# Causal attention: diagonal masks moved from TensorE to GpSimd and VectorE, scores three units ahead

### Which function is being tuned?

```python
x = x + _L0_attn_ref(_layernorm(x, axis=-1), ...)
x = x + _L0_ffn_ref(_layernorm(x, axis=-1), ...)
x = x + _L1_attn_ref(_layernorm(x, axis=-1), ...)
x = x + _L1_ffn_ref(_layernorm(x, axis=-1), ...)

def _L1_attn_ref(x, wq, bq, wk, bk, wv, bv, wo, bo):
    ...
    q = (x @ wq.T + bq).reshape(Bx, Sx, H, DK).transpose(0, 2, 1, 3)
    k = (x @ wk.T + bk).reshape(Bx, Sx, H, DK).transpose(0, 2, 1, 3)
    v = (x @ wv.T + bv).reshape(Bx, Sx, H, DV).transpose(0, 2, 1, 3)
    q, k = _rope(q, k)
    scores = jnp.einsum('bhqd,bhkd->bhqk', q, k)
    causal = jnp.triu(jnp.ones((Sx, Sx), dtype=bool), k=1)
    scores = jnp.where(causal[None, None], -jnp.inf, scores)
    attn = jax.nn.softmax(scores / math.sqrt(DK), axis=-1)
    out = jnp.einsum('bhqk,bhkd->bhqd', attn, v)
    out = out.transpose(0, 2, 1, 3).reshape(Bx, Sx, H * DV)
    return out @ wo.T + bo
```

### What was edited?

The mask matmuls are taken out of `find_maxima` and `score`. In the search VectorE adds a triangle (`beyond`, 512 columns of bf16, the last 128 hold the mask) and takes the maximum in one instruction, which also writes the sum back to PSUM, for the pieces on the diagonal; other pieces keep the plain reduction. In the units on the diagonal GpSimd sets the weights beyond it to zero, behind the exponential, and the mixing and GpSimd's own sum wait for that. LAG goes from 2 to 3, which also moves the pieces in `program`.

```diff
@@ -1283,18 +1283,18 @@
     RING = 8
     BANKS = 2
     SLOTS = 4
-    LAG = 2
+    LAG = 3
     FINDS = 2
     SIDES = 3
     SCALE = float(DH) ** -0.5
+    LOWEST = -3.0e38
     STEPS = PAIRS * BLOCKS
     TOP_MOVES, REST_MOVES, AUX_MOVES = 4, 2, 2
 
     head_w = sb("head_w", [P, 2, CW])
     head_o = sb("head_o", [P, 2, E])
     rotary = sb("rotary", [P, 2, T])
-    masks = sb("masks", [P, 2 * P], BF16)
-    identity_b = sb("identity_b", [P, P], BF16)
+    beyond = sb("beyond", [P, 4 * P], BF16)
     k_both = sb("k_both", [P, 2, 2, 2, T], F32R)
     q_high = sb("q_high", [P, SLOTS, 2, QB], F32R)
     q_low = sb("q_low", [P, SLOTS, 2, QB], F32R)
...
@@ -1607,22 +1608,15 @@
             h, i, at, many = groups(t)[m]
             p, j = divmod(t, BLOCKS)
             n = found_at[piece]
-            if t == 0 and m == 0:
-                pe.wait_ge(cast, 2)
             if m == 0:
                 pe.wait_ge(rest_moved[0], 16 * REST_MOVES * (t + 1))
                 for kind in range(2):
                     pe.wait_ge(top_moved[kind], 16 * TOP_MOVES * (t + 1))
             if n >= FINDS:
                 pe.wait_ge(found_free, n - FINDS + 1)
-            diagonal = at + many == 4 * j + i + 1
             out = found[:, n % FINDS, :]
-            last = pe.matmul(out[:, 0:many * P], q_high[:, t % SLOTS, h, i * P:(i + 1) * P],
-                             k_both[:, p % 2, h, 0, at * P:(at + many) * P], start=True, stop=not diagonal)
-            if diagonal:
-                last = pe.matmul(out[:, (many - 1) * P:many * P], identity_b[:, :], masks[:, P:2 * P],
-                                 start=False, stop=True)
-            last.then_inc(found_full, 1)
+            pe.matmul(out[:, 0:many * P], q_high[:, t % SLOTS, h, i * P:(i + 1) * P],
+                      k_both[:, p % 2, h, 0, at * P:(at + many) * P], start=True, stop=True).then_inc(found_full, 1)
 
         def spread_maxima(piece):
             t = piece[1]
...
@@ -1694,15 +1688,15 @@
                 out = scores[:, k % BANKS, :]
                 pe.matmul(out[:, c0:QB], k_both[:, p % 2, h, 0, keys], q_high[:, t % SLOTS, h, c0:QB],
                           start=True, stop=False)
-                last = pe.matmul(out[:, c0:QB], k_both[:, p % 2, h, 1, keys], q_low[:, t % SLOTS, h, c0:QB],
-                                 start=False, stop=u < 4 * j)
-                if u >= 4 * j:
-                    last = pe.matmul(out[:, c0:c0 + P], identity_b[:, :], masks[:, 0:P], start=False, stop=True)
-                last.then_inc(score_full, 1)
+                pe.matmul(out[:, c0:QB], k_both[:, p % 2, h, 1, keys], q_low[:, t % SLOTS, h, c0:QB],
+                          start=False, stop=True).then_inc(score_full, 1)
 
         def mix(g):
             t, p, j, u, c0 = where(g)
-            pe.wait_ge(weighed, 2 * g + 2)
+            if u < 4 * j:
+                pe.wait_ge(weighed, 2 * g + 2)
+            else:
+                pe.wait_ge(capped, 4 * t + u - 4 * j + 1)
             if u == 0 and t:
                 pe.wait_ge(copied, t)
             if u == 4 * j:
...
@@ -1787,9 +1781,8 @@
                 invert(t)
 
         act.preload_act_table_set(LOG_EXP_SET)
-        act.activation(identity_b[:, :], identity[:, :], ACT.Copy).then_inc(cast, 1)
         act.wait_ge(loaded_masks, 16)
-        act.activation(masks[:, :], outputs[:, 1, 0:2 * P], ACT.Copy).then_inc(cast, 1)
+        act.activation(beyond[:, :], outputs[:, 1, 0:4 * P], ACT.Copy).then_inc(cast, 1)
         open_pieces, scored = deque(), 0
         for atom, what in program:
             while any(needed(atom, what, piece) for _, piece in open_pieces):
...
@@ -1824,8 +1817,19 @@
         pool.tensor_tensor(x[:, :, :], x[:, :, :], out_row.unsqueeze(1).broadcast_to([P, TILES, E]),
                            ALU.add).then_inc(row_added, 1)
         pool.wait_ge(row_added, 1)
+        def cap(g):
+
+            t, p, j, u, c0 = where(g)
+            pool.wait_ge(weighed, 2 * g + 2)
+            block = weights[:, g % RING, :, c0:c0 + P]
+            pool.affine_select(block, block, pattern=[[0, 2], [1, P]], compare_op=ALU.is_ge, fill=0.0, base=0,
+                               channel_multiplier=-1).then_inc(capped, 1)
+            pool.wait_ge(capped, 4 * t + u - 4 * j + 1)
+
         for g in range(TOTAL):
             t, p, j, u, c0 = where(g)
+            if u >= 4 * j:
+                cap(g)
             total, new = sums[:, t % 2, :, c0:QB], weights[:, g % RING, :, c0:QB]
             if u == 0 and t >= 2:
                 bank, n = bank_of(("D", t - 2))
...
@@ -1890,9 +1894,15 @@
             t, m = piece[1:]
             h, i, at, many = groups(t)[m]
             n = found_at[piece]
+            if t == 0 and m == 0:
+                dve.wait_ge(cast, 1)
+            out, most = found[:, n % FINDS, 0:many * P], maxima[:, t % 2, h, i, at // 4:at // 4 + 1]
             dve.wait_ge(found_full, n + 1)
-            dve.tensor_reduce(maxima[:, t % 2, h, i, at // 4:at // 4 + 1], found[:, n % FINDS, 0:many * P], AX.X,
-                              ALU.max).then_inc(found_free, 1)
+            if at + many == 4 * (t % BLOCKS) + i + 1:
+                dve.tensor_tensor_reduce(out, out, beyond[:, (4 - many) * P:4 * P], 1.0, LOWEST, ALU.add, ALU.max,
+                                         most).then_inc(found_free, 1)
+            else:
+                dve.tensor_reduce(most, out, AX.X, ALU.max).then_inc(found_free, 1)
             if m == len(groups(t)) - 1:
                 dve.wait_ge(found_free, n + 1)
                 dve.tensor_reduce(highest[:, t % 2, :, :], maxima[:, t % 2, :, :, 0:t % BLOCKS + 1], AX.X,
...
@@ -2102,8 +2112,7 @@
-    masks = np.concatenate([np.where(column < p, -1e30, 0.0), np.where(column > p, -1e30, 0.0)],
-                           axis=1).astype(np.float32)
+    masks = np.concatenate([np.zeros((P, 3 * P)), np.where(column > p, -1e30, 0.0)], axis=1).astype(np.float32)
```

More of the change, by code:

```diff
@@ L1266, in _, with causal_attention @@
                 turn_hidden(i - 1)
-def causal_attention(nc, ctx, x, xnT, pairs_in, pairs_out, rotary_in, masks_in, minus_identity, identity, out_row):
+def causal_attention(nc, ctx, x, xnT, pairs_in, pairs_out, rotary_in, masks_in, minus_identity, out_row):
     def sb(name, shape, dt=F32):
@@ L1319, in causal_attention @@
     loaded_masks = sem("loaded_masks")
+    capped = sem("capped")
     loaded_r = [sem(f"loaded_r{b}") for b in range(BLOCKS)]
@@ L1552, in _ @@
         load_rotary(0)
-        sp.dma_start(outputs[:, 1, 0:2 * P], masks_in).then_inc(loaded_masks, 16)
+        sp.dma_start(outputs[:, 1, 0:4 * P], masks_in).then_inc(loaded_masks, 16)
         for b in range(1, BLOCKS):
@@ L2055, in run @@
         with ExitStack() as stage:
-            causal_attention(nc, stage, x, xnT, causal_in, causal_out, rotary_in, masks_in, minus_identity, identity,
+            causal_attention(nc, stage, x, xnT, causal_in, causal_out, rotary_in, masks_in, minus_identity,
                              bias_rows[:, 1, :])
```

### Where does the old version spend its time?

One profiled execution on the slowest core, in us unless ns is written; L12 is line 12 of the kernel. 1 busy time (PEld: TensorE's weight loads), 2 busy tenths in 40 slices (PEclk: granted clock), 3 DMA queues, 4 the chain that ended last, 5 costly groups with the idle time before them and its releaser, 6 DMA issues. The chain is left out here.

```text
span 2754.7 us, 28972 instructions
## 1 busy us (share of the span) xinstructions
PE 2477.8 (90%) x10116; PEld 1187.8 (43%) x10116; DVE 1830.8 (66%) x2560; ACT 1896.6 (69%) x1260; POOL 1773.6 (64%) x805
## 2 busy tenths in 40 slices
PE   5899999998999898999987667889999999999996
PEld 3443434343434343433332343445554545545553
DVE  7877777777777777776695754656656655656542
ACT  4799999999999999999999322233333333434343
POOL 2587777777777777777788232355656565565664
PEclk8999999999999999999999767899999999999997
DMA  4231131221311312212100022213122212212200
GB/s 103 48 86 44 37 90 33 60 64 39 86 36 41 82 37 62 60 38 70 32 12 8 8 69 55 70 31 76 44 56 52 59 41 59 53 46 48 58 12 21
DMA packets 87171, 139.82 MB, mean 51 GB/s; under 512 B 15106, under 2 KB 22786, under 8 KB 87026
## 3 DMA queue, kind: packets, MB, share of 16 engines
q1 hardware_dynamic: 87026, 137.96, 20.3%
HBM read 34.47 MB, written 24.07 MB: 21 GB/s over the span
## 5 line engine op out<-in xcount | busy, mean ns | idle before, releaser
L655 POOL TENSOR_TENSOR da_sums<-da_sums,da_weights 128x1024 f32<-128x1024 f32 x442 | 1060.3, 2399 | 172.5 <-ACT da_weights L613 136.2
L757 DVE TENSOR_SCALAR da_weights<-da_scores 128x1024 f32<-128x1024 f32 x512 | 623.7, 1219 | 214.1 <-PE da_scores L544 213.2
L1739 ACT ACTIVATE ca_weights<-ca_scores 128x512 f32<-128x512 f32 (+3 forms) x640 | 309.7, 532 | 619.8 <-PE ca_scores L1697 352.1
L1843 POOL TENSOR_TENSOR ca_sums<-ca_sums,ca_weights 128x1024 f32<-128x1024 f32 (+3 forms) x264 | 520.5, 1971 | 249.6 <-ACT ca_weights L1739 241.3
L559 PE MATMUL da_mixed<-da_weights,da_values 128*64 128x512 f32 x2048 | 558.6, 627 | 6.1 <-ACT da_weights L613 6.1
L543 PE MATMUL da_scores<-da_q_high,da_k_both 128*128 128x512 f32 x1024 | 513.7, 502 | 13.0 <-DVE da_weights L757 7.3
L1894 DVE TENSOR_REDUCE ca_maxima<-ca_found 128x1 f32<-128x512 f32 (+3 forms) x640 | 367.8, 606 | 176.4 <-PE ca_found L1620 101.8
L611 ACT ACTIVATE da_weights<-da_weights,da_eps 128x4096 f32<-128x4096 f32 (+2 forms) x99 | 465.6, 4703 | 0.4
L613 ACT ACTIVATE da_weights<-da_weights 128x4096 f32<-128x4096 f32 (+2 forms) x99 | 457.8, 4624 | 9.4 <-ACT da_weights L611 0.4
L604 ACT ACTIVATE da_weights<-da_weights 128x4096 f32<-128x4096 f32 (+1 forms) x97 | 450.6, 4705 | 15.7 <-DVE da_weights L757 15.3
L544 PE MATMUL da_scores<-da_q_low,da_k_both 128*128 128x512 f32 x1024 | 414.1, 404 | 0.0
(11 more groups left out here) (191 smaller groups left out, 2524.3 us busy)
## 6 DMA issues: line engine op xcount, KB each, us to landing
ca_k_both<-ca_top SPq DMA_DIRECT2D x128, 128.0 KB, 2.4
ca_q_high<-ca_top SPq DMA_DIRECT2D x128, 128.0 KB, 2.4
da_q_high<-da_top SPq DMA_DIRECT2D x124, 128.0 KB
k_store<-da_top SPq DMA_DIRECT2D x112, 128.0 KB
da_k_both<-k_store SPq DMA_DIRECT2D x28, 512.0 KB
ca_k_both<-ca_rest SPq DMA_DIRECT2D x64, 128.0 KB, 2.4
ca_q_low<-ca_rest SPq DMA_DIRECT2D x64, 128.0 KB, 2.4
da_q_low<-da_rest SPq DMA_DIRECT2D x62, 128.0 KB
```

The source lines that it names most:

```text
L655: pool.tensor_tensor(total, total, weights[:, u % RING, :], ALU.add).then_inc(summed, 1)
L757: dve.tensor_scalar(weights[:, g % RING, :], scores[:, g % 2, :], -2.0, 0.0, ALU.mult, ALU.max).then_inc(clipped, 1)
L1739: act.activation(weights[:, g % RING, h, c0:QB], scores[:, k % BANKS, c0:QB], ACT.Exp, scale=SCALE).then_inc(weighed, 1)
L1843: pool.tensor_tensor(total, total, new, ALU.add).then_inc(summed, 1)
```

### How fast was the old version?

| | |
|---|---|
| median of 3 runs | 2751.89 us (2748.76 to 2754.17) |
| the profiled execution | 2756.43 us, span 2754.7 us |
| TensorE matmul, weight load | 2477.8 us (90%), 1187.8 us (43%) |
| VectorE, ScalarE, GpSimd | 1830.8 us (66%), 1896.6 us (69%), 1773.6 us (64%) |
| search matmuls, L1620 (x640) | 262.4 us |
| score matmuls, L1695 and L1697 (x640 each) | 267.6 us and 235.6 us |
| mixing matmuls, L1712 (x1280) | 304.9 us |
| VectorE's maxima, L1894 (x640) | 367.8 us |
| exponentials, L1739 (x640) | 309.7 us |
| GpSimd's sums, L1843 (x264) | 520.5 us |

### Faster or slower?

New time over old: 0.9881, so faster.

The changed kernel took 2719.28 us (median of 4 runs, 2717.95 to 2724.09) against 2752.05 us before: a ratio of 0.9881 (95% interval 0.9868 to 0.9893), 32.8 us faster. Measured a second time, beside other runs of the kernel before, it took 2718.29 us against 2754.71 us, 0.9869 (0.9853 to 0.9884).

The account below looks back on a forecast made before the run. TensorE was taken to set the pace of the causal attention, busy 196 of 200 us. Two thirds of 72 us for the mask matmuls, 47 us, less 5 us gave 42 us net and 2710 us, range 2682 to 2742 us.

Parts of the forecast that it names:

- The worth of the matmuls: Causal attention, TensorE: taking off 512 mask matmuls in scores and search was to save 47 us.
- The price per matmul: Diagonal blocks on TensorE: a mask delays the next head's scores from 0.46 to 0.60 us, 0.14 us each, at most 72 us.
- two thirds: Share of the 72 us counted as gain, since a part meets waits for VectorE and for banks that stay: 47 us.
- The additions: Work moved to VectorE and GpSimd, mostly hidden: 5 us taken off for the selection's delay and searches that return later.
- searches that return later: Masked search on VectorE returning later to TensorE: covered, together with the selection before the mixing, by 5 us taken off.
- VectorE's masked search: Search on the diagonal: addition and maximum together 0.70 to 0.80 us, some 10 to 25 us over 256 pieces, mostly hidden.
- GpSimd's selection: Between exponential and mixing: 128 selections of 256 columns at 0.73 us, about 90 us of work, into GpSimd's gaps.
- The lead: Between exponential and mixing: a third unit of lead gives about one more unit, 2 to 3 us, for the selection.
- The sum: Whole kernel: 47 us gained less 5 us, 42 us net, giving 2710 us.
- The way in which it would have been slower: Selection costing a full sum, 2.4 us: TensorE waits some 4 us in each of 32 steps, about 2830 us; slower 0.12.

### Why was the prediction right in its main term and a little high in its sum?

The main cause of the faster time is TensorE's 512 mask matmuls, which stood on the path that sets the pace. With those matmuls left out and nothing in their place, and all else as before, the kernel ran 43.8 us faster (2712.37 against 2756.2 us). With the masks moved to the other two engines and the lead unchanged it ran 41 us faster (2715.18 us). With the lead alone lengthened it did not gain at all (2757.72 against 2756.2 us).

Most of the gain lies in the steady part of the causal attention. From the end of the copy that closes the fourth step, where the first pair of heads is done, to the end of the last step's copy, the kernel before and the kernel with no mask anywhere took (length, TensorE, weight load, VectorE, ScalarE, GpSimd, each with its instructions, clock, DMA share and GB/s):

```profile
1857.98:2716.13 858.15, 839.00 (x3958) 437.31 (x3957) 489.75 (x822) 340.89 (x717) 515.69 (x257) 1.00 0.21 49
```

```profile
1848.92:2669.87 820.95, 798.11 (x3532) 418.69 (x3530) 489.40 (x822) 337.99 (x717) 515.34 (x257) 1.00 0.21 51
```

This stretch is 37 us shorter, and TensorE's busy time in it 41 us. TensorE's granted clock is 1.00 in both, the upper of its two levels (2.4 GHz), so the clock does not explain the gain there.

**The worth of the matmuls: 47 us forecast, 43.8 us measured.** The price per matmul was taken as 0.14 us, 72 us in all, and two thirds of that counted. The price holds for a mask with another score matmul behind it. It does not hold for the second head's mask, which has the mixing behind it. Before, in a unit with masks (start, duration, engine, line, instruction):

```profile
2138.68 0.40 PE L1697 MATMUL ca_scores<-ca_q_low,ca_k_both 128*128 128x512 f32 x1
2138.92 0.23 PE L1700 MATMUL ca_scores<-ca_masks,ca_identity_b 128*128 128x128 bf16 x1
2139.08 0.65 PE L1712 MATMUL ca_mixed<-ca_weights,ca_values 128*64 128x512 f32 x2
```

and in a unit of the same kernel without:

```profile
2163.09 0.40 PE L1697 MATMUL ca_scores<-ca_q_low,ca_k_both 128*128 128x512 f32 x1
2163.41 0.65 PE L1712 MATMUL ca_mixed<-ca_weights,ca_values 128*64 128x512 f32 x2
```

From the last score matmul to the mixing are 0.40 us with a mask and 0.32 us without: 0.08 us for the mask, since the mixing starts 0.32 us behind a score matmul anyway, where another score matmul follows in 0.23 us, and the mask fills part of that gap. Nor does the price hold in every block. Over the diagonal units between 1860 and 2650 us, set against units of the same width in the kernel with no masks, the first head's mask is worth 0.13 us (median) where the scores have 256 columns or more, but 0.08 us where they have 128; the second head's is worth 0.07 us in front of the mixing at every width. On average that is 0.10 us, 26 us for the 256 masks of the scores, and without these alone the kernel gained 18.3 us (14.6 to 23.7). The search's 256 masks were worth the other 25.5 us; their price was not read by itself, and at 0.14 us each would be 36 us.

So the factor of two thirds stood in for two things, a price that was too high and time lost again in waits, and how they divide is open. The waits that show are small. In the stretch above TensorE's idle time (its length less the busy time) grew from 19.2 to 22.8 us, under 4 us. The search's weight load waited 90.3 us in all for VectorE to free a bank before, and 100.2 us with no mask anywhere, but this is not all lost time: TensorE's whole idle time from the first scores to the last copy is less, 51.8 us before and 56.8 us without the masks. Waits over the whole stage, before and then with no masks (us, times, longest):

```profile
PEld ca_found L1620 <- DVE ca_maxima L1894: 90.3, 127, 2.3
```

```profile
PEld ca_found L1620 <- DVE ca_maxima L1892: 100.2, 156, 2.3
```

Some waiting can also stand inside a matmul's record: a score matmul at 2094.36 us of the changed kernel is recorded with 0.80 us where its neighbours have 0.40 us. One place without gain is the last step, in which GpSimd's sums set the end: from the first to the last they take 34.2 us before and 34.2 us with no masks. That the product of 0.14 us and two thirds, 47 us, came so near to 43.8 us is in part luck: no row stood behind the two thirds, and the 0.14 us was too high for many of the masks.

**The additions: 5 us forecast for them and for searches that return later, 3 to 7 us measured.** With the old lead the kernel with the masks moved took 2.8 us more than the one with no masks at all; with the longer lead in both, the difference was 7 and 4 us by the two measurements of the changed kernel. All of these are of the size of the noise. VectorE's masked search was estimated at 0.70 to 0.80 us and took 0.70 us plus a read of 0.14 us; VectorE's busy time grew by 10 us (1830.8 to 1840.7 us), the low end of the 10 to 25 us that were estimated. GpSimd's selection was priced at 0.73 us by an addition of its size and took 0.41 us. The Trainium skill, "GPSIMD Engine Reference", section "4.1 Engine selection", says that GpSimd is about twice as slow as VectorE for operations with two inputs and near line rate with one; this trace agrees in kind, with 0.41 us for the one-input selection against 0.73 us for the two-input addition on GpSimd itself. So the nearest row was too dear a stand-in for the selection, by almost half. Most selections lay in GpSimd's waits for weights. In the last step there are no such waits: its sums went from 34.2 to 35.4 us, 0.3 us for each selection of 0.40 us, and with the old lead TensorE stood idle for 4.4 us in front of the mixing, waiting for selections, while the sums were still behind.

**The lead: forecast as room for the selection, measured as no help.** The prediction gave the third unit of lead the task of hiding the selection. With two units the mixing's weight load waited 8.3 us in all for selections, with three 8.4 us, and its matmuls 4.9 and 3.4 us, nearly all in the last step. And it was given no price, but seems to have one: the longer lead came out on the slower side in each of the three pairs, by 1.5 us with the masks on TensorE (1.0011, 1.0001 to 1.002), by 1.9 us with no masks, and by some 4 to 7 us with the masks moved; only the first of these is clear of noise. In the traces the delay arises in the first pair of heads: from the first scores to the copy that ends the fourth step, 199.1 us became 207.5 us by the lead alone, 194.3 us became 199.0 us with no masks, and 196.6 us became 201.3 us with the masks moved; by the copy of the first step the three were already 5.7, 3.7 and 7.2 us late (part of it because the mixing of a step's end now stands a unit later in the order). From there to the copy that ends the stage the lead gained little back: 858.2 us became 856.0 us, 821.0 us became 819.0 us, and 828.4 us became 825.7 us. From the first scores to the end of the program each kernel with the longer lead took 2 to 4 us more. What in the order of the first steps costs it was not tried.

**The sum.** Forecast were 47 us less 5, 42 us and 2710 us; measured are 32.8 and 36.4 us in two measurements, 2719 and 2718 us, inside the range. The step that failed is the lead: taken as free and as room for the selection, it hid next to nothing and came out 2 to 7 us dearer. The rest of the difference is the matmuls' worth, 3 us below the forecast, and what the additions took beyond their 5 us, if anything.

**The way in which it would have been slower.** It needed a selection as long as a full sum, 2.4 us. At 0.41 us it was a sixth of that, and after the change GpSimd's sums and selections still waited 175 us for weights in a window of 1000 us.

### What carries over to other kernels?

A small matmul on the pacing engine costs the distance that it puts between its neighbours, and here that depended on what stands behind it and on the width of the neighbours: read it at each kind before adding up. Of the 72 us that one distance gave for all 512, 43.8 us came back. Moving such work to engines that wait is cheap as long as they do wait; look for the stretch where they don't, here the last step, in which GpSimd sets the end. When a change comes with slack "to make room", run it without the slack: here the kernel came out some 4 to 7 us faster without it, a difference on the edge of the noise.

### What did the runs show of the hardware that was not expected?

- A 128-column bf16 mask matmul between fp32r matmuls of 512 columns adds only 0.04 us before the next starts, but that next one then holds TensorE for 0.31 us (2138.37 to 2138.68) where others take 0.23 us: most of the 0.14 us lies in the neighbour, not in the mask. A score matmul behind the mixing is as slow to let the next one start, with no mask near it (0.34 us, 2164.42 to 2164.76). The mask and its neighbours in the kernel before:

```profile
2138.09 0.40 PE L1697 MATMUL ca_scores<-ca_q_low,ca_k_both 128*128 128x512 f32 x1
2138.33 0.23 PE L1700 MATMUL ca_scores<-ca_masks,ca_identity_b 128*128 128x128 bf16 x1
2138.37 0.48 PE L1695 MATMUL ca_scores<-ca_q_high,ca_k_both 128*128 128x512 f32 x1
2138.68 0.40 PE L1697 MATMUL ca_scores<-ca_q_low,ca_k_both 128*128 128x512 f32 x1
```

- VectorE's add with a maximum is recorded as two instructions, 0.70 us and an accumulator read of 0.14 us for 512 columns. At the start of the stage two such pieces in a row start 0.62 us apart (1650.77 and 1651.39), so the read overlaps the next piece and costs little:

```profile
1650.77 0.70 DVE L1902 CUSTOM_DVE_ANT_0 ca_found<-ca_found,ca_beyond 128x512 f32<-128x512 f32 x1 [0.37 <-PE ca_found L1618]
1651.39 0.14 DVE L1902 DVE_READ_ACCUMULATOR2_ANT ca_maxima<- 128x1 f32 x1
1651.39 0.73 DVE L1902 CUSTOM_DVE_ANT_0 ca_found<-ca_found,ca_beyond 128x512 f32<-128x512 f32 x1
```
